# Pairing the quantization work of an FP4 feed-forward stage and moving its PSUM copies to ScalarE

## The edit

Weight chunks are taken in pairs by a new function that alternates between the two on VectorE and replaces drains by waits on VectorE's own semaphore. Two token tiles share one quantization 1,024 wide (two of 256 in the last slice). Copies out of PSUM after transposes go to ScalarE. To make room, `wdr` lies over `q3`, `q4` and `qbf`, and `x1t` has one buffer.

```diff
+def _emit_quant2(p, out_bfs, t0s, t1s, t2s, blk, boffs, W):
...
+    for c in range(2):
+        bm = blk[:, boffs[c]:boffs[c] + nb]
+        hs = blk[:, boffs[c] + nb:boffs[c] + 2 * nb]
+        t0, t1, t2 = t0s[c], t1s[c][:, 0:W], t2s[c][:, 0:W]
+        out = out_bfs[c]
+        chains.append([
...
+        ])
+    nst = len(chains[0])
+    for s in range(nst):
+        for c in range(2):
+            if last[c]:
+                p.ve.wait_ge(p.ved.h, last[c])
+            chains[c][s]().then_inc(p.ved.h, 1)
+            last[c] = p.ved.bump()
+    return max(last)
...
-    x1t = [nc.alloc_sbuf_tensor(f"x1t{i}", [128, D], F32) for i in range(2)]
-    wdr = nc.alloc_sbuf_tensor("wdr", [128, FFN_I], F32)
+    x1t = nc.alloc_sbuf_tensor("x1t", [128, D], F32)
+    wdr = nc.alloc_sbuf_tensor_at("wdr", [128, FFN_I], F32,
+                                  offset=nc.lookup_mloc(q3).addr)
...
-            p.ve.wait_ge(p.ted.h, te_tr[i])
-            p.ve.tensor_copy(
+            p.se.wait_ge(p.ted.h, te_tr[i])
+            p.se.activation(
                 strided_ap(xqT, i * 128, [[S, ND], [1, 128]]),
-                pb_bf[:].rearrange("p (j c) -> p j c", j=ND)).then_inc(p.ved.h, 1)
+                pb_bf[:].rearrange("p (j c) -> p j c", j=ND),
+                AF.Identity, scale=1.0).then_inc(p.sed.h, 1)
...
+                for rp in range(nrc // 2):
+                    row0 = gu * FFN_I + hs0 + rp * 256
+                    for c in range(2):
+                        if wk >= 2:
+                            p.sy.wait_ge(p.ved.h, ve_wq[wk - 2])
+                        p.sy.dma_start(out=wrow[c][:],
+                                       in_=wgu_h.ap()[row0 + c * 128:
+                                                      row0 + (c + 1) * 128, :]) \
+                            .then_inc(sw[c].h, 16)
+                        wv = sw[c].bump(16)
+                        p.ve.wait_ge(sw[c].h, wv)
+                        wk += 1
                     if te_wtr_prev is not None:
                         p.ve.wait_ge(p.ted.h, te_wtr_prev)
...
+                    vq = _emit_quant2(
+                        p, [qbf[:, 0:D], qbf[:, D:2 * D]],
+                        [wrow[0][:], wrow[1][:]], [q1, q3], [q2, q4],
+                        blk, [0, 256], D)
+                    ve_wq[wk - 2] = vq
+                    ve_wq[wk - 1] = vq
...
                 ve_hprev[tc % 2] = p.ved.bump()
+                if tc % 2 == 0:
+                    continue
                 p.ve.drain()
...
+                if hw == 512:
+                    _emit_quant(p, hb[:, 0:1024], hh[:][:, 0:1024],
+                                q1, q2, blk, 1024).then_inc(p.ved.h, 1)
...
             if rc == 0:
                 p.sy.wait_ge(sw[0].h, sw[0].v)
                 p.sy.wait_ge(sw[1].h, sw[1].v)
+                p.sy.wait_ge(p.ved.h, p.ved.v)
+                p.sy.wait_ge(p.ted.h, p.ted.v)
```

More of the change, by code:

```diff
@@ L501, in _emit_quant @@
     return p.ve.tensor_tensor(out_bf, t1, t2, ALU.mult)
+def _emit_quant2(p, out_bfs, t0s, t1s, t2s, blk, boffs, W):
+    nb = W // 16
+    r3 = lambda ap: ap.rearrange("p (nb w) -> p nb w", w=16)
+    b3 = lambda ap: AP(ap.tensor, ap.offset, [list(ap.ap[0]), list(ap.ap[1]), [0, 16]])
+    last = [0, 0]
+    chains = []
+    for c in range(2):
[4 more added lines that the diff above has]
+        chains.append([
+            lambda t0=t0, bm=bm: p.ve.tensor_reduce(
+                bm.rearrange("p (nb one) -> p nb one", one=1), r3(t0),
+                axis=AX.X, op=ALU.max, apply_absolute_value=True),
+            lambda bm=bm: p.ve.tensor_scalar(bm[:], bm[:], 1.0 / 6.0, 1e-12,
+                                             ALU.mult, ALU.max),
+            lambda bm=bm, hs=hs: p.ve.tensor_scalar(hs[:], bm[:], 0.5, None,
+                                                    ALU.mult),
+            lambda bm=bm: p.ve.reciprocal(bm[:], bm[:]),
+            lambda t0=t0, t1=t1, bm=bm: p.ve.tensor_tensor(
+                r3(t1), r3(t0), b3(bm[:]), ALU.mult),
+            lambda t1=t1, t2=t2: p.ve.tensor_scalar(
+                t2.bitcast(I32), t1.bitcast(I32), 0x7F800000, None,
+                ALU.bitwise_and),
+            lambda t2=t2: p.ve.tensor_scalar(t2, t2, 1.0, None, ALU.max),
+            lambda t2=t2: p.ve.tensor_scalar(
+                t2.bitcast(I32), t2.bitcast(I32), 0x7F800000, None,
+                ALU.bitwise_xor),
+            lambda t1=t1, t2=t2: p.ve.tensor_tensor(t1, t1, t2, ALU.mult),
+            lambda t1=t1: p.ve.tensor_scalar(t1, t1, 8388608.0, 8388608.0,
+                                             ALU.add, ALU.subtract),
+            lambda t2=t2: p.ve.tensor_scalar(
+                t2.bitcast(I32), t2.bitcast(I32), 0x7F800000, None,
+                ALU.bitwise_xor),
+            lambda t2=t2, hs=hs: p.ve.tensor_tensor(r3(t2), r3(t2), b3(hs[:]),
+                                                    ALU.mult),
+            lambda t1=t1, t2=t2, out=out: p.ve.tensor_tensor(out, t1, t2,
+                                                             ALU.mult),
+        ])
[7 more added lines that the diff above has]
+    return max(last)
@@ L547, in make_l0_ffn @@
     q2 = nc.alloc_sbuf_tensor("q2", [128, D], F32)
+    q3 = nc.alloc_sbuf_tensor("q3", [128, D], F32)
+    q4 = nc.alloc_sbuf_tensor("q4", [128, D], F32)
+    qbf = nc.alloc_sbuf_tensor("qbf", [128, 2 * D], BF16)
     blk = nc.alloc_sbuf_tensor("blk", [128, 544], F32)
-    qbf = nc.alloc_sbuf_tensor("qbf", [128, D], BF16)
     hqT = nc.alloc_sbuf_tensor("hqT", [128, NHC * S], BF16)
@@ L561, in make_l0_ffn @@
     hh = nc.alloc_sbuf_tensor("hh", [128, 2 * 512], F32)
-    hb = nc.alloc_sbuf_tensor("hb", [128, 512], BF16)
+    hb = nc.alloc_sbuf_tensor("hb", [128, 1024], BF16)
     _wa = nc.lookup_mloc(xqT).addr
@@ L591, in narrative @@
             p.ve.wait_ge(p.sed.h, se_xn)
-            _emit_quant(p, qbf[:], q0[:], q1, q2, blk, D).then_inc(p.ved.h, 1)
+            _emit_quant(p, qbf[:, 0:D], q0[:], q1, q2, blk, D).then_inc(p.ved.h, 1)
             ve_q.append(p.ved.bump())
@@ L600, in narrative @@
             if i >= 2:
-                p.te.wait_ge(p.ved.h, ve_evac[i - 2])
+                p.te.wait_ge(p.sed.h, ve_evac[i - 2])
             for j in range(ND):
@@ L606, in narrative @@
             te_tr.append(p.ted.bump())
-            p.ve.wait_ge(p.ted.h, te_tr[i])
-            p.ve.tensor_copy(
+            p.se.wait_ge(p.ted.h, te_tr[i])
+            p.se.activation(
                 strided_ap(xqT, i * 128, [[S, ND], [1, 128]]),
-                pb_bf[:].rearrange("p (j c) -> p j c", j=ND)).then_inc(p.ved.h, 1)
-            ve_evac.append(p.ved.bump())
-        ve_xqT = ve_evac[-1]
+                pb_bf[:].rearrange("p (j c) -> p j c", j=ND),
+                AF.Identity, scale=1.0).then_inc(p.sed.h, 1)
+            ve_evac.append(p.sed.bump())
+        se_xqT = ve_evac[-1]
         wk = 0
         ve_wq = {}
-        ve_wtr_evac = {}
+        se_wtr_evac = {}
         te_wtr_prev = None
         ve_hprev = {0: None, 1: None}
-        ve_htr_evac = None
+        se_htr_evac = None
         for (hs0, hw) in SLICES:
@@ L633, in narrative @@
                     if te_wtr_prev is not None:
                         p.ve.wait_ge(p.ted.h, te_wtr_prev)
[L635 to L647, removed]
+                    elif wk == 2:
+                        p.ve.wait_ge(p.ted.h, te_tr[-1])
+                    vq = _emit_quant2(
+                        p, [qbf[:, 0:D], qbf[:, D:2 * D]],
+                        [wrow[0][:], wrow[1][:]], [q1, q3], [q2, q4],
+                        blk, [0, 256], D)
@@ new lines, in narrative @@
+                    ve_wq[wk - 2] = vq
+                    ve_wq[wk - 1] = vq
+                    p.te.wait_ge(p.ved.h, vq)
+                    if wk >= 4:
+                        p.te.wait_ge(p.sed.h, se_wtr_evac[wk - 4])
+                    elif wk == 2:
+                        p.te.wait_ge(p.sed.h, se_xqT)
+                    for c in range(2):
+                        pb_bf = pq[4 + c][:].bitcast(BF16)
+                        for j in range(ND):
+                            inst = p.te.transpose(
+                                pb_bf[:, j * 128:(j + 1) * 128],
+                                qbf[:, c * D + j * 128: c * D + (j + 1) * 128],
+                                ident[:])
@@ L650, in narrative @@
                     dstT = wgTs if gu == 0 else wuTs
[L651 to L658, removed]
+                    p.se.wait_ge(p.ted.h, te_wtr_prev)
+                    p.se.activation(
+                        strided_ap(dstT, rp * 256, [[512, ND], [1, 128]]),
+                        pq[4][:].bitcast(BF16).rearrange("p (j c) -> p j c", j=ND),
+                        AF.Identity, scale=1.0)
+                    p.se.activation(
+                        strided_ap(dstT, rp * 256 + 128, [[512, ND], [1, 128]]),
+                        pq[5][:].bitcast(BF16).rearrange("p (j c) -> p j c", j=ND),
```

(86 more changed lines are left out.)

## What the kernel has to compute

```python
def fp4_quant_dequant(x):
    xb = x.reshape(shape[:-1] + (shape[-1] // 16, 16))
    scale = jnp.maximum(jnp.max(jnp.abs(xb), axis=-1, keepdims=True) / 6.0, 1e-12)
    idx = jnp.searchsorted(_MID, jnp.abs(xb / scale))
    return (_GRID[idx] * jnp.sign(xb / scale) * scale).reshape(shape)
def fp4_linear(x, w):
    return jnp.einsum('bsk,nk->bsn', fp4_quant_dequant(x), fp4_quant_dequant(w))
# x: 2048 x 1024 per core; w_gate, w_up: 2816 x 1024; w_down: 1024 x 2816
h = jax.nn.silu(fp4_linear(x, w_gate)) * fp4_linear(x, w_up)
g = jax.nn.silu(fp4_linear(h, w_down))
x = x + s * g
```

## Baseline

| quantity | before |
|---|---|
| median time of 3 runs | 7301.18 us (7295.6 to 7414.56) |
| profiled execution | 7307.88 us; span of its slowest core 7306.3 us |
| TensorE matmuls busy (PE) | 3679.3 us, 50% |
| VectorE busy (DVE) | 2499.0 us, 34% |
| ScalarE busy (ACT) | 1123.2 us, 15% |
| gate matmuls of the slice loop (L671) | 293.4 us, 568 ns each |
| up matmuls of the slice loop (L676) | 205.3 us, 423 ns each |
| silu of the slice loop (L685) | 53.9 us in 96, idle before it 1739.7 us, ended by PE |
| first chunk quantized, last slice matmul | 1730.6 us, 3635.6 us from the start |

### Profiler output for the unedited kernel

One profiled execution on the slowest core, in us unless ns is written; L12 is line 12 of the kernel. 1 busy time (PEld: TensorE's weight loads), 2 busy tenths in 40 slices (PEclk: granted clock), 3 DMA queues, 4 the chain that ended last, 5 costly groups with the idle time before them and its releaser, 6 DMA issues.

```text
span 7306.3 us, 46413 instructions; the slowest of 8 cores (7257.3 to 7306.3 us)
## 1 busy us (share of the span) xinstructions
PE 3679.3 (50%) x15304; PEld 1534.4 (21%) x15560; DVE 2499.0 (34%) x4249; ACT 1123.2 (15%) x1840; POOL 54.1 (1%) x67
## 2 busy tenths in 40 slices
PE   2844444400324232323302625642988988898891
PEld 1311010100101010111201212211433433343340
DVE  2111010177464646565576231123111211111112
ACT  2233333300000000000000131103211111121121
POOL 0000000000000000000000000000000000000000
PEclk9855555555657575656556868875999999998796
DMA  3000000001000000000001522144022112202203
GB/s 84 1 12 12 0 12 0 18 29 38 3 23 0 23 0 23 3 20 14 0 32 56 154 73 21 12 130 102 1 47 47 29 18 47 46 1 47 46 1 135
DMA packets 104761, 248.16 MB, mean 34 GB/s; under 512 B 39984, under 2 KB 40496, under 8 KB 103504
## 3 DMA queue, kind: packets, MB, share of 16 engines
q0 software_dynamic: 62720, 84.73, 7.3%
q1 hardware_dynamic: 41808, 160.45, 6.5%
HBM read 287.80 MB, written 41.94 MB: 45 GB/s over the span
## 4 chain that ended last, share of the span: by engine, by line
PE 48%; DVE 23%; ACT 9%; DMA 7%; issue 6%; DVEq 5%; another core or an unknown queue 0%; POOL 0%; ACTq 0%; SPq 0%; POOLq 0%
PE pq L1329 12%; PE pq L1355 12%; PE pq L671 4%; PE pq L998 3%; PE pq L384 3%; PE pq L676 3%; ACT a_expA L357 3%; DMA d_b2r<-b_row 2%; DVE b_q L483 2%; DVE b_q L499 2%; DVE b_q L493 2%; ACT a_expB L358 2%; PE pq L342 2%; PE pq L386 2%; PE pq L268 2%
## 5 line engine op out<-in xcount | busy, mean ns | idle before, releaser
L1329 PE MATMUL pq<-d_tT,d_w1e 128*128 128x512 bf16 x4012 | 920.8, 390 | 40.9 <-ACT d_hTh L1337 35.1
L1355 PE MATMUL pq<-d_w2e,d_hTh 128*128 128x512 bf16 x4016 | 905.5, 385 | 38.1 <-ACT d_hTh L1337 33.6
L1371 DVE SCALAR_TENSOR_TENSOR d_acc<-pq,d_comb,d_acc 128x512 f32<-128x512 f32 x256 | 192.3, 751 | 1654.2 <-PE pq L1355 1654.2
L1337 ACT ACTIVATE d_hTh<-pq,d_b1s 128x512 bf16<-128x512 f32 x512 | 351.6, 687 | 1272.8 <-PE pq L1329 1272.8
L1329 PEld LDWEIGHTS pq<-d_tT,d_w1e 128*128 128x128 bf16 x4096 | 408.8, 100 | 552.0 <-issue 129.1
L1355 PEld LDWEIGHTS pq<-d_w2e,d_hTh 128*128 128x128 bf16 x4096 | 403.4, 99 | 540.3 <-issue 116.2
L384 PE MATMUL pq<-a_expA,a_vsb 128*65 128x512 bf16 x320 | 194.2, 607 | 571.9 <-DVE a_expB L369 292.4
L706 PE MATMUL pq<-b_ident_s,b_hb 128*128 128x128 bf16 x352 | 52.7, 299 | 805.8 <-DVE b_hb L501 805.8
L366 DVE TENSOR_TENSOR a_expA<-a_expA,a_masks_s 128x512 bf16<-128x512 bf16 x128 | 54.5, 425 | 964.3 <-ACT a_expB L358 964.3
L998 PE MATMUL pq<-c_xn2T,c_wsl 128*128 128x512 bf16 x1003 | 260.2, 403 | 164.9 <-ACT c_ga L1008 81.7
L685 ACT ACTIVATE b_sg<-pq 128x512 f32<-128x512 f32 (+1 forms) x96 | 53.9, 562 | 1739.7 <-PE pq L676 1739.7
(11 more groups left out here) (197 smaller groups left out, 3993.7 us busy)
## 6 DMA issues: line engine op xcount, KB each, us to landing
d_w1e<-w1T POOLq DMA_DIRECT2D x8, 4096.0 KB, 26.5
d_w2e<-w2T POOLq DMA_DIRECT2D x8, 4096.0 KB, 26.3
b_wrow<-wgu SPq DMA_DIRECT2D x44, 512.0 KB, 3.7
b_xt<-x SPq DMA_DIRECT2D x32, 512.0 KB, 4.5
b_wdr<-wd SPq DMA_DIRECT2D x8, 1408.0 KB, 6.7
a_xt<-x SPq DMA_DIRECT2D x16, 512.0 KB, 3.8
s<-a_s0c SPq DMA_DIRECT2D x16, 512.0 KB, 2.8
b_st_<-s SPq DMA_DIRECT2D x16, 512.0 KB, 5.5
```

Source lines behind the costliest of these rows:

```text
L1329: inst = p.te.matmul(bank[:], w1e[:, j * MOE_H + hc * 128: j * MOE_H + (hc + 1) * 128], tT[:, j * S + hf * 512: j * S + (hf + 1) * 512], s ...
L1337: p.se.activation(hTh[:, hc * 512:(hc + 1) * 512], bank[:], AF.Gelu, bias=b1s[:, e * 16 + hc: e * 16 + hc + 1]) \
L1355: inst = p.te.matmul(bank[:], hTh[:, j * 512 + tr * 128: j * 512 + (tr + 1) * 128], w2e[:, j * D + dh * 512: j * D + (dh + 1) * 512], star ...
L1371: p.ve.scalar_tensor_tensor(a_sl, bank[:], ce, a_sl, ALU.mult, ALU.add)
```

## Measured

Faster: a run takes 5.2% less time than it did.

The ratio of the changed kernel to the one before is 0.9475, 95% interval 0.9424 to 0.9527: faster by 5.25%. Taken from 7301.18 us that is 6918 us (6881 to 6956), 383 us less. The spans of the eight cores are 7257 to 7306 us before and 6899 to 6925 us after.

What follows compares the result with a forecast made beforehand. The prediction held that no engine is full in the slice loop, one tile's work being a serial chain. Its terms, -260-20+18-31+7 = -286 us, gave 7,015 us, range 6,950 to 7,110.

Steps and rivals of the forecast that it cites:

- the main term: Slice loop of the first FFN: pairing token tiles makes 22.7 us of 29.3; 40 pairs save about 260 us, eight narrow 20.
- the term for the weight chunks: Weight stage: a pair of chunks goes from 26.1 to about 26 us, no gain over 22 pairs, give or take 40 us.
- the second tile's matmuls: Slice loop: the second tile of a pair finds the clock up, so its matmuls take about 3.6 us.
- the slice ends: Each slice's end waits for sixteen transposes and two ScalarE copies, 3 us more, six times: +18 us.
- Two interleaved quantizations: Weight stage: quantizing both chunks of a pair, interleaved, should take about 21 us.
- The loads: Weight stage: row buffers are freed only at the pair's end, so two loads stand open, about 4.8 us together.
- Copies moved to ScalarE: Input tiles and down pieces: about 0.8 us saved in each of 16 tiles and 24 pieces, -31 us.
- the first down load: Start of the down weights: the first load is exposed, +7 us.
- The risk that was named: Pairs: no clock rise (+130), dearer semaphore waits, 8 us loads (+110): about 7,260 us; chances 0.05 within 2%, 0.01 slower.

## Review

### Why the prediction was right on the main cause and too small in the sum

The kernel became 5.25% faster; taken from 7301.18 us that is 383 us (345 to 421 by the interval), 6918 us, where the prediction had 7015 us and 6950 as its lower end. The traces of one core give 348 to 352 us. The direction and the main term were right; the term for the weight chunks was wrong by about 80 us.

**Main cause: two token tiles share one wait.** This is what made the kernel faster. The prediction said that a tile of the slice loop is a serial chain, that a pair would take 22.7 us in place of two cycles of together 29.3, and that 40 wide pairs and 8 narrow ones would save 280 us. The pair takes 22.7 us (181.7 us for eight), and with only the tiles taken singly again, and all else of the change left in, the part of the kernel that quantizes the gate and up weights and runs the token loops (1912.0 us before, 1571.5 after) took 276.1 us more, and the kernel's ratio went back to 0.9931. So the pairing carries 276 of the 352 us, and all the rest of the change together 76.

**What the pairing's gain is made of.** A pair gained 29.4-22.7 = 6.7 us. The wider VectorE instructions give 2.6 of it: with the tiles paired but each quantized by itself, a pair took 25.3 us and the weights and loops 104.9 us more. The remaining 4.1 us are what now stands open once per pair (silu, product and handoffs, about 2 us by TensorE's waits: 2 x 8.77 = 17.5 us before against 15.7 with the tiles paired and the quantizations narrow), and, by subtraction, about 2 us for the second tile's matmuls at the higher clock.

**The clock.** The prediction took the second tile's matmuls at the high clock, 3.6 us for sixteen. They run so, 1.89 us per eight, while the first tile's take 3.62 and 2.65 or the like. TensorE's idle wait ahead of the first tile is the reason: with 48 extra matmuls put into it, both tiles of nearly every pair ran at 1.89, the granted clock of the first slice's loop was 0.99 (the 2.4 GHz level) in place of 0.70 (a mix of 1.2 and 2.4), and the weights and loops took 68.7 us less, though TensorE's busy time in that loop nearly doubled. The Trainium skill, "TensorE: Matmul & The Clock Gate", section "Part 1: The HAM clock gate", says that "the default state is throttled, and activity releases the throttle"; this case's traces agree, by 0.99 against 0.70.

**The step that failed: the weight chunks.** The prediction put them at no gain, plus 18 us for the slice ends. Together with what else lies between the first reduction and the last transposes they gained 340.5-276.1 = 64.4 us, so this step was off by 82 us. What gained it is the new function, which alternates two chunks on VectorE and has no drains: with the old drained code put back for the pairs alone, the weights and loops took 71.3 us more, so that all else in this step together cost about 7 us. In the prediction's own sum two terms were mis-sized:

- Two interleaved quantizations were put at 21 us, without a working; against the prediction's own 2 x 11.34 us for two drained ones that is 1.7 us of gain. They take 18.9 against 22.3 with drains, 3.4 us of gain: a step of 0.69 us starts 0.60 us after the one before it, where with drains it is 0.77. Over 22 pairs 21-18.9 = 2.1 us is 46 us. Each step waits on the semaphore for its own chunk's step before, and the other chunk's step runs in between; the even 0.60 us say that the wait is over before it is reached. One chain alone with semaphore waits and no drains was not run, so what the waits cost without the alternation stays open. The Trainium skill, "Perfetto Trace Analysis", section "Optimizing Scalar/DVE Operations", says that the write-acknowledgement half of a VectorE instruction's fixed cost overlaps with the next instruction; the 0.09 us by which the records of alternating steps overlap here agree, and with drains between them there is no overlap.
- The loads were taken to stand open by 4.8 us before each of 22 pairs, 106 us. They stand open by 5.4 us (86.5/16), but only 16 times: the first pair of each of the six slices was loaded during the token loop before it (for the first slice, during the input tiles). That is 19 us. The mechanism itself was right: with the buffers freed after the step that last reads them, no wait for a load was left and the weights and loops took 49.4 us less.

The other 17 us are smaller. A slice's end costs 4.16 us from last transposes to first matmul against 2.06, 2.1 more where 3 was predicted; and each slice's first quantization no longer waits for the transposes and copy ahead of it, an estimated 1.3 us each (its first reduction started 1.0 us after the transposes' start, 2073.10 against 2072.06, and now starts 0.3 us ahead of it, 2003.79 against 2004.12). That makes 6 x 0.9 + 6 x 1.3 = 13 us; the last 4 were not traced to a cause.

**Copies moved to ScalarE.** Predicted -31 us, with +7 for the first down load; measured -8 in the input tiles and -4 in the down weights and what follows, the first load included. In the down weights VectorE was freed of the copy and then waited for the next row block, whose load is issued only when the third piece is quantized: before and after, by the view of that buffer (us in total, times),

```profile
  DMA b_wdr<-wd: 34.9, 7
```

```profile
  DMA b_wdr<-wd: 52.3, 8
```

which is 17.4 us more of waiting. Of it 7.06 us is the first load, which the new place of `wdr` exposes, as predicted; in the other 10.3 us, gain of the copies turned into waiting. In the input tiles the sum took 0.8 us off each of 16 and 0.5 came; why not more was not traced.

**The risk that was named** (the clock not rising, dearer waits, 8 us of exposed load in each pair, ending at 7260 us) came about in none of its three parts: the second tile ran at 1.89 us per eight, the interleaved chain was cheaper than the drained one, and the loads stood open by 5.4 us. Its sum does not quite follow either: loads at 8 us in place of 4.8 over 22 pairs are 70 us, and the other 40 of its 110 can only be the dearer waits, to which it gives no price.

### What to carry to other kernels

Where an engine takes its instructions in order and waits once per tile for a chain through the others, put the independent work of two tiles ahead of the wait: here the two tiles' matmuls, one wide quantization, one wait, 6.7 us a pair. Count a shared wait with its frequency: a load reckoned open in each pair stood open in 16 of 22, because the buffers were idle during the loop between. And release a buffer at the step that last reads it, not at the end of the chain; here that alone took 49 us off the weights and loops.

### What the runs showed of the hardware that was not expected

Work that nobody needs made the loops faster. 48 unread matmuls per pair raised the granted clock of the first slice's loop from 0.70 to 0.99 and shortened its pairs from 22.7 to 20.7 us, and the weights and loops took 68.7 us less. The kernel's median in those runs was 6867.49 us, against 6926.21 in the one run of the changed kernel taken with them.

Two independent chains alternated on VectorE run at 18.9 us where the same 26 steps in two drained chains take about 22.3 (with the drained code put back, from the first reduction at 1764.23 to the last product's end at 1786.51). A dependent step behind a drain starts 0.77 us after one of 0.69, an independent step 0.60 to 0.61 us after it, whether it belongs to another chain or to the same. A likely reading is that the difference is the wait for the previous step's write, which another chain's step fills; no run here shows what the time is spent on.
